# Attention scores in narrow products, sums and reciprocals each in one transfer, and a new order table

### What is the reference?

```python
qkv = clip(einsum('bsd,ed->bse', xn, Wqkv), -8, 8)
q, k, v = split(qkv)
q = layer_norm(q, q_ln_w, q_ln_b); k = layer_norm(k, k_ln_w, k_ln_b)
scores = einsum('bqhd,bkhd->bhqk', q, k) * 32 ** -0.5
scores = scores + slopes * (key position - query position)
scores = where(key <= query, scores, -1e30)
probs = softmax(scores)
attn = einsum('bsd,ed->bse', einsum('bhqk,bkhd->bqhd', probs, v), Wout)
W = mean(abs(weight_real), axis=1, keepdims=True) * sign(weight_real)
out = x + attn + einsum('bsi,oi->bso', xn, W) + bias
```

### Which lines change?

Each product of `scores`, `maxima` and the mask is made in four products of 32 output partitions each, with the same moving columns. For a tile with a mask the order is: product and mask of the first 32 output partitions, then of the next. The chunks whose exponentials are added go from keys 1, 2, 4 and 6 to 1, 2, 3 and 5 of the second half of the queries. The sums go straight from SBUF to SBUF in one transfer, and the reciprocals come back in one transfer and not in four. On POOL the normalising and the low parts come behind other chunks, and the tables `NATS` and `PV_AFTER` are new.

```diff
--- before.py
+++ after.py
@@ -69,7 +69,6 @@
     q_scr = nc.dram_tensor("q_scr", [HEADS, 2 * DH, TOK], F16, kind="Internal").ap()
     k_scr = nc.dram_tensor("k_scr", [HEADS, 2 * DH, TOK], F16, kind="Internal").ap()
     v_scr = nc.dram_tensor("v_scr", [NT, P, HEADS * DH], F32, kind="Internal").ap()
-    s_scr = nc.dram_tensor("s_scr", [2 * GROUPS, GH, HALF], F32, kind="Internal").ap()
     r_scr = nc.dram_tensor("r_scr", [2 * GROUPS, GH, HALF], F32, kind="Internal").ap()
     base_scr = nc.dram_tensor("base_scr", [NT, P, DM], F32, kind="Internal").ap()
 
@@ -201,10 +200,9 @@
         fill_ld = sem("fill_ld")
         rowa_ld = sem("rowa_ld")
         rowb_ld = sem("rowb_ld")
-        s_st = sem("s_st")
         s_ld = sem("s_ld")
         r_st = sem("r_st")
-        r_ld = sem("r_ld")
+        r_ld = [sem(f"r_ld{s}") for s in range(2)]
         base_ld = [sem(f"base_ld{s}") for s in range(2)]
         out_st = [sem(f"out_st{s}") for s in range(2)]
 
@@ -287,12 +285,12 @@
             at = max(0, P * t - HALF * qb)
             return qb, t, at, HALF - at
 
-        NATS = [3, 4, 3, 2, 5, 5, 3, 4, 4, 4, 3, 2]
+        NATS = [3, 4, 3, 4, 2, 5, 3, 4, 5, 3, 3, 3]
         assert sum(NATS) == ITEMS
 
 
-        PV_AFTER = {(0, 3): [-2], (2, 1): [-1], (3, 0): [0], (4, 2): [1], (5, 2): [2], (6, 2): [3],
-                    (7, 1): [4], (7, 3): [5], (8, 3): [6], (9, 3): [7, 8], (11, 0): [9]}
+        PV_AFTER = {(0, 2): [-2], (2, 1): [-1], (3, 0): [0], (4, 2): [1], (5, 2): [2], (6, 2): [3],
+                    (7, 1): [4], (8, 2): [5], (9, 1): [6], (10, 0): [7], (11, 0): [8], (11, 2): [9]}
 
         def due(c, j):
 
@@ -300,7 +298,7 @@
 
 
 
-        ADDED = (1, 2, 4, 6)
+        ADDED = (1, 2, 3, 5)
         DIRECT = [qb == 0 or t not in ADDED for qb, t in CHUNKS]
         ADDS = len(ADDED) - 1
 
@@ -432,10 +430,8 @@
             def sums_out(m):
 
                 sp.wait_ge(s_out, m + 1)
-                sp.dma_start(s_scr[m], os_sb[m % 2][0:P:DH, 1, :]).then_inc(s_st, 16)
-                sp.wait_ge(s_st, 16 * (m + 1))
                 need(sp, rec_done, m - 1)
-                sp.dma_start(rin[m % 2], s_scr[m].rearrange("j (a q) -> (j a) q", q=16)).then_inc(s_ld, 16)
+                sp.dma_start(rin[m % 2], os_sb[m % 2][0:P:DH, 1, :]).then_inc(s_ld, 16)
 
             def recips_in(m):
 
@@ -443,9 +439,8 @@
                 sp.dma_start(r_scr[m].rearrange("j (a q) -> (j a) q", q=16), rout[m % 2]).then_inc(r_st, 16)
                 sp.wait_ge(r_st, 16 * (m + 1))
                 need(sp, on_done, m - 1)
-                for j in range(GH):
-                    sp.dma_start(rb[m % 2][j * DH:(j + 1) * DH, :], r_scr[m, j].partition_broadcast(DH))\
-                      .then_inc(r_ld, 16)
+                sp.dma_start(rb[m % 2], r_scr[m].unsqueeze(1).broadcast_to([GH, DH, HALF]))\
+                  .then_inc(r_ld[m % 2], 16)
 
             def load_base(t, p):
                 need(sp, c_out, t - 1)
@@ -563,7 +558,7 @@
             def o_norm(n, qb):
 
                 m = blk_no(n, qb)
-                pool.wait_ge(r_ld, 16 * GH * (m + 1))
+                pool.wait_ge(r_ld[m % 2], 16 * (m // 2 + 1))
                 o = os_sb[m % 2][:, 0, :]
                 nc.gpsimd.tensor_tensor(o, o, rb[m % 2], ALU.mult).then_inc(on_done, 1)
 
@@ -594,13 +589,13 @@
                     if not DIRECT[c] and CHUNKS[c][1] > ADDED[0]:
                         add_in(n, c)
                     if n > 0:
-                        if c == 0:
+                        if c == 1:
                             o_norm(n - 1, 0)
-                        if c == 3:
+                        if c == 4:
                             o_low(n - 1, 0)
-                        if c == 5:
+                        if c == 7:
                             o_norm(n - 1, 1)
-                        if c == 10:
+                        if c == 11:
                             o_low(n - 1, 1)
             for qb in range(2):
                 o_norm(GROUPS - 1, qb)
@@ -751,7 +746,7 @@
                                 o_high(n - 1, 0)
                             if (c, j) == (2, 1):
                                 os_copy(n - 1, 1)
-                            if (c, j) == (9, 0):
+                            if (c, j) == (10, 3):
                                 o_high(n - 1, 1)
                             if (c, j) == (2, 3) and n < GROUPS - 1:
                                 if n == 1:
@@ -945,9 +940,9 @@
                         nat_item(n + 1, pos)
                     elif pos == 0:
                         row_out(n, use(GROUPS, 0), row_b, rowb_ld)
-                    if pos == 15 and n > 0:
+                    if pos == 22 and n > 0:
                         recips(n - 1, 1)
-                    if pos == 31:
+                    if pos == 32:
                         recips(n, 0)
 
             def c_out_step(t, p):
@@ -1061,9 +1056,11 @@
                 q, k = qs[s % STACKS], ks[s % STACKS]
                 pe.wait_ge(nat_out, use(s, pos) + 1)
                 for i, key, width, col in parts:
-                    ins = nc.tensor.matmul(ps[:, NATB[use(s, pos) % RB], col:col + width],
-                                           q[0:P - 1, i // 4, j, i % 4 * P:(i % 4 + 1) * P], k[0:P - 1, j, key:key + width],
-                                           start=True, stop=True)
+                    for r in range(0, P, DH):
+                        at = i % 4 * P + r
+                        ins = nc.tensor.matmul(ps[r:r + DH, NATB[use(s, pos) % RB], col:col + width],
+                                               q[0:P - 1, i // 4, j, at:at + DH], k[0:P - 1, j, key:key + width],
+                                               start=True, stop=True)
                 ins.then_inc(nat_done, 1)
 
             def row(src, at):
@@ -1119,12 +1116,13 @@
                 q, k = qs[n % STACKS], ks[n % STACKS]
                 q0 = qb * HALF + at
                 need(pe, exp_done, x - RB + 1)
-                dst = ps[:, TRB[x % RB], 0:w]
                 diagonal = q0 == P * t
-                ins = nc.tensor.matmul(dst, k[:, j, t * P:(t + 1) * P], q[:, qb, j, at:at + w],
-                                       start=True, stop=not diagonal)
-                if diagonal:
-                    ins = nc.tensor.matmul(dst[:, 0:P], idb, mtr, start=False, stop=True)
+                for r in range(0, P, DH):
+                    dst = ps[r:r + DH, TRB[x % RB], 0:w]
+                    ins = nc.tensor.matmul(dst, k[:, j, t * P + r:t * P + r + DH], q[:, qb, j, at:at + w],
+                                           start=True, stop=not diagonal)
+                    if diagonal:
+                        ins = nc.tensor.matmul(dst[:, 0:P], idb[:, r:r + DH], mtr, start=False, stop=True)
                 ins.then_inc(st_done, 1)
 
             def with_v(k):
```

### Where does the old version spend its time?

How to read it: one execution, slowest core, us unless ns; L and a number is a source line. 1 busy time by engine, 2 the same in 40 slices (tenths; PEclk the granted TensorE clock), 3 DMA queues, 4 the chain that set the end, 5 groups by cost and what they waited for, 6 DMA issues and landing times.

```text
span 1466.2 us, 24641 instructions
## 1 busy us (share of the span) xinstructions
PE 1388.3 (95%) x9128; PEld 624.5 (43%) x9128; DVE 756.4 (52%) x1758; ACT 563.2 (38%) x1081; POOL 470.0 (32%) x332
## 2 busy tenths in 40 slices
PE   3899999999999997999999999999999999979998
PEld 2455454444454443444443443343333333334443
DVE  7666355544455531115776777777767777101111
ACT  4445023232232320000266676666666666600000
POOL 4222022222222220000034444444444445545443
PEclk9899999999999998999999999999999999989999
DMA  6454122322223228211212232322222221125453
GB/s 235 151 179 143 65 65 65 83 66 65 65 64 75 75 58 229 96 65 66 79 45 76 76 79 78 83 79 75 76 75 75 75 79 40 55 80 184 137 165 115
DMA packets 145398, 136.96 MB, mean 93 GB/s; under 512 B 83616, under 2 KB 112416, under 8 KB 145120
## 3 DMA queue, kind: packets, MB, share of 16 engines
q1 hardware_dynamic: 48285, 90.90, 19.8%
q10 hardware_dynamic: 97027, 44.89, 11.8%
HBM read 93.16 MB, written 42.47 MB: 92 GB/s over the span
## 4 chain that ended last, share of the span: by engine, by line
PE 63%; issue 19%; POOL 8%; DMA 4%; ACT 3%; DVE 2%; SPq 1%; POOLq 0%; ACTq 0%; DVEq 0%
PE ps L991 42%; PE ps L1147 6%; PE ps L1124 5%; PE ps L1064 4%; PE ps L1152 3%; POOL arena L589 3%; PE ps L1044 2%; ACT arena L722 2%; PE ps L1127 1%; DMA s_scr<-arena 1%; DMA arena<-s_scr 1%; POOL arena L568 1%; POOL small L531 1%; SPq L354 1%; POOL arena L578 1%
## 5 line engine op out<-in xcount | busy, mean ns | idle before, releaser
L991 PE MATMUL ps<-arena 128*128 128x512 f16 x3584 | 796.4, 382 | 28.8 <-DVE arena L865 10.3
L991 PEld LDWEIGHTS ps<-arena 128*128 128x128 f16 (+1 forms) x3584 | 350.5, 98 | 447.9 <-issue 14.1
L722 ACT ACTIVATE arena<-ps 128x512 f32<-128x512 f32 (+3 forms) x768 | 329.6, 497 | 204.7 <-PE ps L1127 99.7
L896 DVE CUSTOM_DVE_ANT_0 ps<-ps,arena 128x128 f32<-128x128 f32 (+3 forms) x512 | 239.5, 519 | 74.9 <-PE ps L1064 74.2
L589 POOL TENSOR_TENSOR arena<-arena 128x2048 f32<-128x2048 f32 (+1 forms) x48 | 183.0, 3812 | 230.7 <-ACT arena L722 228.7
L1124 PE MATMUL ps<-arena 128*128 128x512 f16 (+3 forms) x768 | 239.4, 329 | 15.7 <-ACT arena L722 14.3
L1064 PE MATMUL ps<-arena 127*128 127x512 f16 (+3 forms) x768 | 226.1, 327 | 3.9 <-DVE arena L900 3.8
L900 DVE TENSOR_REDUCE arena<-ps 128x1 f16<-128x512 f32 x256 | 164.6, 687 | 65.4 <-PE ps L1064 65.3
L865 DVE TENSOR_SCALAR arena<-ps 128x1024 f32<-128x1024 f32 x48 | 58.8, 1225 | 253.2 <-PE ps L991 225.3
L1147 PE MATMUL ps<-arena 128*32 128x512 f32 (+3 forms) x1536 | 164.0, 499 | 0.4 <-issue 0.2
L1124 PEld LDWEIGHTS ps<-arena 128*128 128x128 f16 x768 | 74.0, 97 | 164.5 <-ACT arena L722 103.9
(11 more groups left out here) (51 smaller groups left out, 836.0 us busy)
## 6 DMA issues: line engine op xcount, KB each, us to landing
arena<-in_x SPq DMA_DIRECT2D x32, 512.0 KB, 4.6
arena<-in_wqkv_t SPq DMA_DIRECT2D x48, 256.0 KB, 4.0
base_scr<-arena SPq DMA_DIRECT2D x16, 512.0 KB, 2.8
q_scr<-arena ACTq DMA_DIRECT2D x16, 512.0 KB, 4.1
k_scr<-arena ACTq DMA_DIRECT2D x16, 512.0 KB, 4.4
v_scr<-arena SPq DMA_DIRECT2D x16, 512.0 KB, 2.9
arena<-r_scr SPq DMA_DIRECT2D x128, 64.0 KB, 2.1
arena<-base_scr SPq DMA_DIRECT2D x16, 512.0 KB, 3.9
```

Source lines behind the costliest of these rows:

```text
L722: nc.scalar.activation(p32[k % PSLOTS][:, j, 0:w], ps[:, TRB[x % RB], 0:w], ACT.Exp, scale=SCALE).then_inc(exp_done, 1)
L896: ins = nc.vector.tensor_tensor_reduce(tile, tile, mnat[:, HALF - width:HALF], scale=-1.0, scalar=3e38, op0=ALU.add, op1=ALU.min, accum_ou ...
L991: ins = nc.tensor.matmul(dst[c], lhs(k, a), wparts[:, k, b, c * HALF:(c + 1) * HALF], start=(k == 0 and (a, b) == order[0]), stop=(k == KT ...
```

### How fast was the old version?

| | before |
|---|---|
| three timed runs | 1464.18, 1466.06 and 1466.68 us, median 1466.06 us |
| profiled execution: its own time, its span | 1468.06 us, 1466.2 us |
| mean granted PE clock | 0.986 of full speed |
| busy in the span | PE 1388.3 us (95%), DVE 756.4, ACT 563.2, POOL 470.0 us |
| busy from 900 to 1000 us, amid the attention | PE 97.26 us, DVE 73.21, ACT 65.75, POOL 44.05 us |
| the same from 1100 to 1200 us | PE 95.80 us, DVE 73.02, ACT 64.37, POOL 45.88 us |
| PE L1124, scores, 128 wide output partitions | 239.4 us, 768 matmuls |
| PE L1064, row maxima | 226.1 us, 768 matmuls |
| PE L1147, product with v | 164.0 us, 1536 records |
| PE L1127, masks | 106.2 us, 512 matmuls |
| PE L1152, product with ones | 99.4 us, 1024 records |
| POOL L568, normalising, idle before it for the reciprocals | 239.7 us |

### What was expected?

PE, busy over 95%, was taken to bound the attention. The terms summed as 1466 - 30 - 3 - 3 + 5 + 9 = 1444 us; the forecast was 1442 us, range 1414 to 1478 us.

### Faster or slower?

Change in run time: -2.3%.

The changed kernel takes 1431.51 us (median of four runs, 1427.02 to 1435.19), the kernel before 1466.37 us in the same comparison: a ratio of 0.977, with a 95% interval of 0.975 to 0.979, or 34.9 us less. The profiled execution after has a span of 1433.4 us, against 1466.2 us before.

A forecast was written before the change was run, and what follows sets the result against it.

The forecast's parts named there:

- The switches: In the attention, some 11 visits to `with_v` in each of 16 groups cost about 0.17 us each; all-narrow products save 30 us.
- the shorter way of sums and reciprocals: In the attention, it was called mostly off the path, since POOL waits for it while PE works.
- the order and the transfers together: The new order of the work and the single transfers may save another 3 us.
- The new order itself: New order of the work, forecast only jointly with the single transfers: they may save 3 us.
- The masked tiles: 128-column tiles with masks become eight products, and wider masked tiles also cost more: 9 us more, a third of the bound.
- The bound of 28 us: Most that masked tiles could add: about 0.1 us for each of eight tiles per group, half that for 16 others.
- The shorter chunk of ones: One chunk of ones less by 128 columns saves a set of 0.22 us per group, 3 us.
- The forecast for the v stage: First group's maxima lie between wide v-stage products in about 28 places and now switch twice each: 5 us more.
- The rival: Strict order runs a masked tile's four quarters one behind another: 14 us more per group, about 1690 us; any slowdown 0.21.

### Why was the prediction near, and which of its steps failed?

Forecast 1442 us (1414 to 1478; the terms of its sum give 1444 us), measured 1431.5 us. The main cause of the 34.9 us is the one that was forecast, the switches of TensorE between products of 128 and of 32 output partitions; but it reaches the end of the kernel only because another part of the change takes a wait out of its way. The narrow products alone, on the kernel before, took 1468.7 us against 1465.9 us: nothing. With the second normalising of each group moved behind the first add, and its two conversions a step later, they took 1429.2 us against 1466.7 us.

- The switches, forecast at 0.17 us per visit and 30 us in all: right in kind, somewhat low. PE's busy time in the attention went from 542.1 us to 504.3 us with the narrow products and the later normalising, 38 us less, or 0.22 us for each of some 176 visits. With only the row maxima narrow, which adds 465 stays between wide products, the kernel took 1547.3 us; by the attention's length and PE's idle time that is 0.19 us per stay. The Trainium skill, TensorEngine Tiling (Array Packing), section Key Properties, states that a change of the tiling mode drains the engine; these times agree.
- The step that failed: "the shorter way of sums and reciprocals is mostly off the path, since POOL waits for it while PE works", with 3 us for the order and the transfers together, for which the forecast gives no row. POOL's idle time of 239.7 us before the normalising looked harmless. But POOL works in order, its adds stood behind that wait, ScalarE's buffers behind the adds, and PE behind ScalarE. With slow PE work this cost PE little. With shorter PE work the wait took the whole gain: ScalarE waited 46.8 us for adds in place of 28.2 us, PE idled 46.1 us in place of 20.9 us, and its clock was at half for 23.9 us in place of 3.4 us. With the normalising behind the first add the kernel became 39 us faster, and ScalarE no longer waited for adds.
- The same step once more: going back to the old transfers in the changed kernel, all else kept, made it some 22 us slower (1454.1 us). In the new order the sums of one half stand in the queue of SP (SyncE) behind the reciprocals of the other, and VectorE, which stands still for them, holds the maxima and PE: PE waited 30.0 us for VectorE's maxima in place of 15.4 us. The direct way of the sums is not what helps, since from issue to VectorE's reciprocals both ways take 4.1 to 6.3 us; by the traces it is the one issue of 0.55 us for the reciprocals in place of four of 1.72 us in all, though no run parts the two. With the order of VectorE as before, the two single transfers were worth 4.5 us only (1429.2 to 1424.7 us).
- The new order itself, forecast as a small gain, is none once the narrow products and the later normalising are there: with the old tables, added chunks and places of the reciprocals, and the new transfers, the kernel took 1424.7 us, about 7 us less than the whole change. Which of these parts costs it stays open.
- The masked tiles, feared at 9 us: nothing. Eight narrow products of 128 columns take 0.11 us, what the two wide ones took. (The bound of 28 us counts 16 wider masked tiles in a group, which has 24; as the cost is nothing, this does no harm.)
- The shorter chunk of ones, forecast at 3 us: no run has it alone. With all products wide it did not show (PE busy for 541.4 against 542.1 us), as the new table has twelve visits to the product with v in a group and not eleven.
- The forecast for the v stage, 5 us more for its 28 switched places: 5.7 us from its first product for the maxima to the first score tile. The stage ends 7.2 us later, but 1.5 us of that lie ahead of those places.
- The rival, that the quarters of a masked tile would run one behind the other and give about 1690 us: refuted. With the masks between them in the program, a tile of 512 columns and its mask still take 0.27 us.

So the cause was foreseen, but that its gain arrived was luck: the interlocking of the parts was missed, and the change happened to hold the part that it needs. The same argument about switches, applied to the narrow products alone, would have forecast much the same time, and the kernel gained nothing.

Order and transfers without the narrow products gave 1454.5 us, 11 us less than before, and left PE idle for only 5.6 us of the attention. The effects are not a sum of parts: nothing from the narrow products alone and 11 us from the rest alone, but 34.9 us together.

### What carries over to other kernels?

Before time is taken from the engine that bounds a stretch, follow each in-order neighbour through the same stretch: idle time ahead of one instruction is harmless only if nothing that the bounding engine needs stands behind it in that queue. Here moving one normalising per group on POOL behind an add (and two conversions a step later) was worth 39 us, once PE's work was short enough for it to matter. Products of different tile shapes are best not alternated on TensorE: here a stay among the others cost 0.17 to 0.22 us, and making all of them narrow cost nothing. And a lone part that measures as nothing isn't shown useless; look whether its work shrank and idle time grew by as much.

### What did the runs show of the hardware?

In this kernel the four column quarters of TensorE run side by side even though each has a chain of its own. In the program a masked tile's products alternate, score then mask for each quarter; on the chip (kernel after, PE's timeline):

```profile
960.30 0.39 PE L1122 MATMUL ps<-arena 128*32 128x512 f16 x4
960.52 0.23 PE L1125 MATMUL ps<-arena 128*32 128x128 bf16 x4
960.57 0.39 PE L1122 MATMUL ps<-arena 128*32 128x512 f16 x4
```

All four score products come first, all four masks 0.22 us later, and the tile costs 0.27 us. The Trainium skill, TensorE: Matmul & The Clock Gate, section The mechanism, states that matmuls start and end strictly in program order; by that the masks of the first quarters would have held up the later score products and the tile would have cost about 0.9 us (an estimate, four times the 0.22 us of a score product). Here the measurement decides against it.

Narrow products of 128 columns, each with its weight load, come to 14 ns apiece, four side by side (eight in 0.11 us). The Trainium skill, TensorEngine Tiling (Array Packing), section Restrictions, states that column tiling rules out the fast weight load; with the 128 to 512 moving columns of this kernel no row shows a cost of that: 512 narrow columns take 0.22 us, as the wide ones did.

The direct transfer of the sums, from 4 partitions to 128, took 1.9 us from its issue to the reciprocals at the attention's end, where no more q and k are loaded; the way through DRAM took 3.2 to 4.2 us there. Amid the attention, beside the loads of a later group's q and k, both took 4.1 to 6.3 us.
